# Pairwise field interaction: TensorE's unrolled program becomes one tile written out and a loop over seven

### Which function is being tuned?

```python
xi = x[:, IDX_I, :]
xj = x[:, IDX_J, :]
out = jnp.einsum('bpd,ped->bpe', xi, W) * xj      # 4096 x 496 x 64
```

### Which lines change?

TensorE's program is written by a Python function of a tile. It is called once with the constant tile 0, and once inside a loop that the engine itself runs for t = 1 to 7 with t in a register. The waits on `step_done` and `x_loaded` inside the loop compare with values worked out from t. The slot is now numbered by the step in the tile, which gives the same slots, since 128 steps are a multiple of four. The programs of the other engines are unchanged.

```diff
+    assert N_STEPS % PSUM_SLOTS == 0
 ...
         @block.tensor
         def _(pe):
-            for t in range(TILES):
+            def products_of_tile(t, first):
                 x_seen = w_seen = 0
                 for o, step in enumerate(STEPS):
-                    so_far = t * N_STEPS + o
-                    slot = so_far % PSUM_SLOTS
-                    if so_far >= PSUM_SLOTS:
-                        pe.wait_ge(step_done, so_far - PSUM_SLOTS + 1)
+                    slot = o % PSUM_SLOTS
+                    if not first or o >= PSUM_SLOTS:
+                        pe.wait_ge(step_done, t * N_STEPS + (o - PSUM_SLOTS + 1))
 ...
                     while x_seen <= max(lower, upper) // 2 // LOAD_SLABS:
-                        pe.wait_ge(x_loaded[x_seen], 16 * (t + 1))
+                        pe.wait_ge(x_loaded[x_seen], t * 16 + 16)
                         x_seen += 1
-                    while t == 0 and w_seen <= w_load_end[o]:
+                    while first and w_seen <= w_load_end[o]:
                         pe.wait_ge(w_loaded[w_seen], 16)
                         w_seen += 1
 ...
                     last.then_inc(step_ready, 1)
+
+            products_of_tile(0, True)
+            with pe.Fori(1, TILES) as t:
+                products_of_tile(t, False)
```

### What did one profiled run look like?

How to read it: one execution, slowest core, us unless ns; L and a number is a source line. 1 busy time by engine, 2 the same in 40 slices (tenths; PEclk the granted TensorE clock), 3 DMA queues, 4 the chain that set the end, 5 groups by cost and what they waited for, 6 DMA issues and landing times.

```text
span 1333.6 us, 9978 instructions
## 1 busy us (share of the span) xinstructions
PE 1159.3 (87%) x4096; PEld 314.0 (24%) x4096; DVE 1190.8 (89%) x1088; POOL 0.2 (0%) x4
## 2 busy tenths in 40 slices
PE   7999889888898888988898888989889898899980
PEld 2222222222222222222222222222222222222220
DVE  6999989999898889999899998989989999899990
POOL 0000000000000000000000000000000000000000
PEclk9999999999999999999999999999999999999995
DMA  9999999999999999999999999999999999999995
GB/s 381 428 431 429 426 430 431 429 430 427 430 426 425 430 426 429 426 429 427 427 427 428 428 426 429 429 426 428 427 427 429 427 427 427 428 430 427 427 428 228
DMA packets 46126, 562.43 MB, mean 422 GB/s; under 512 B 5120, under 2 KB 5120, under 8 KB 14336
## 3 DMA queue, kind: packets, MB, share of 16 engines
q1 hardware_dynamic: 35712, 520.11, 91.6%
q10 hardware_dynamic: 10368, 41.69, 7.7%
HBM read 41.68 MB, written 520.09 MB: 421 GB/s over the span
## 4 chain that ended last, share of the span: by engine, by line
DMA 73%; DVE 20%; issue 4%; PE 0%; ACTq 0%; DVEq 0%
DMA out_laid<-store_ring 73%; DVE store_ring L198 18%; DVE store_ring L194 2%; DMA w_t<-in_w 1%; PE products L227 0%; ACTq L162 0%; DVEq L120 0%
## 5 line engine op out<-in xcount | busy, mean ns | idle before, releaser
L227 PE MATMUL products<-x_t,w_t 64*128 64x512 f32 x4096 | 1159.3, 645 | 137.4 <-DVE store_ring L198 105.0
L198 DVE TENSOR_TENSOR store_ring<-products,x_t 128x1024 f32<-128x1024 f32 x960 | 1105.0, 1217 | 105.5 <-DMA out_laid<-store_ring 93.1
L227 PEld LDWEIGHTS products<-x_t,w_t 64*128 64x128 f32 x4096 | 314.0, 186 | 981.8 <-DVE store_ring L198 893.9
L194 DVE TENSOR_TENSOR store_ring<-products,x_t 64x512 f32<-64x512 f32 x128 | 87.9, 687 | 4.3 <-DMA out_laid<-store_ring 2.4
L251 POOL MEMSET const-bfloat16-1.0<- 128x1 bf16 x1 | 0.1, 102 | 0.0
L251 POOL MEMSET const-uint8-127<- 128x1 uint8 x1 | 0.1, 101 | 0.0
L251 POOL MEMSET const-float32-0.0<- 128x1 f32 x1 | 0.1, 99 | 0.2 <-issue 0.2
L251 POOL MEMSET const-float32-1.0<- 128x1 f32 x1 | 0.1, 98 | 0.0
## 6 DMA issues: line engine op xcount, KB each, us to landing
out_laid<-store_ring SPq DMA_DIRECT2D x248, 2048.0 KB, 36.6
x_t<-in_x ACTq DMA_DIRECT2D x64, 512.0 KB, 11.1
w_t<-in_w ACTq DMA_DIRECT2D x8, 992.0 KB, 28.4
```

The lines of the kernel that those rows point to most:

```text
L194: last = nc.vector.tensor_tensor(store_ring[half(h), at:at + COLS], products[half(h), slot, h * COLS:(h + 1) * COLS], x_t[half(h), m, :], ...
L198: last = nc.vector.tensor_tensor(store_ring[:, at:at + 2 * COLS].rearrange("p (q b) -> p q b", q=2), products[:, slot, :].rearrange("p (q ...
L227: last = nc.tensor.matmul(products[:, slot, banks[h] * COLS:(banks[h] + 1) * COLS], w_t[half(h), at:at + P], x_t[half(h), sender // 2, :], ...
```

### How long did it take before?

| | before |
|---|---|
| median of 3 runs | 1335.85 us (1335.71 to 1335.94) |
| profiled execution, own time | 1335.42 us |
| its span | 1333.6 us |
| TensorE matmul busy | 1159.3 us (87%) |
| VectorE busy | 1190.8 us (89%) |
| DMA, mean | 422 GB/s |

### What did the forecast say?

The prediction took transfers to HBM as the bound, with TensorE's added arithmetic and loop-edge stops hidden and at most 1.3 us returned by fewer fetches. Sum: 0 to within a microsecond or two, so 1,335.6 us, between 1,333.0 and 1,341.0.

### What happened to the run time?

About level: a run takes 0.15% more time than it did.

| | before | after |
|---|---|---|
| median of 20 runs, us | 1335.76 | 1337.82 |
| profiled execution, own time, us | 1335.42 | 1337.65 |
| its span, us | 1333.6 | 1335.9 |

The ratio is 1.0015 with a 95% interval of 1.0009 to 1.0021: 2.06 us slower, small but clear. The lowest of 20 runs after (1337.55) is above the highest before (1336.6).

A forecast was written before the change was run, and what follows sets the result against it.

The forecast's parts named there:

- The transfers to HBM set the pace: In the loop's stretch, DMA transfers bound the time: the store queue alone fills 91.6% of the 16 engines' span.
- Arithmetic of under 0.15 us per step disappears: On TensorE, a step takes 1.28 us with 1.13 busy, so register arithmetic within the free 0.15 us costs nothing.
- a stop of up to some 15 us at the loop's edge: At a taken branch, VectorE's roughly 15 us free per tile makes up the stop; seven queued stores keep DMA busy.
- A shorter program could return 1.3 us at most: TensorE's instruction fetch, 0.1% of DMA time, could save at most 1.3 us, only if the loop's body isn't fetched again.
- The strongest way to the other side: Register waits leave a 186 ns weight load uncovered per TensorE step: 1.32 us steps, 36 us more; slower overall given 0.19.

### Why was the prediction right in its range and wrong in its sum?

**The main cause.** The change makes TensorE execute some 900 more instructions, the register additions ahead of its waits, and in this kernel each executed instruction, on TensorE and on the otherwise idle GpSimd alike, costs the one DMA engine that finishes last about 2.2 ns (all these executions were recorded by the profiler). 904 more recorded instructions took 2.06 us, 2.28 ns each. Four other kernels show the same price:

| what was changed | instructions recorded, more or fewer | time, us | ns each |
|---|---|---|---|
| the loop on TensorE (the change) | +904 | +2.06 | 2.28 |
| the same register loop on the idle GpSimd, TensorE untouched | +911 | +1.70 | 1.87 |
| constant waits on GpSimd | +4,097 | +9.39 | 2.29 |
| fulfilled constant waits on TensorE, unrolled | +840 | +1.98 | 2.36 |
| bf16 matmuls, half of the matmul and weight-load records | -4,096 | -8.67 | 2.12 |

The engine, the kind of instruction and the place in the program differ; the count sets the time. Fetched bytes do not: the change fetched 24 packets of 16 KB fewer and was slower. In the run with constant waits on GpSimd these ran only in the second half of the kernel, and the last DMA engine lost time only there (0.92 us at store 100, 9.97 us at store 239).

**The luck in the range.** The forecast was 1,335.6 us, within 1,333.0 to 1,341.0, from a sum of nothing to within a microsecond or two. The time lay inside because the change adds only 904 instructions, not because a term allowed for them: with 4,097 more, constant waits on GpSimd, the kernel took 1345.23 us.

**"The transfers to HBM set the pace": right, but too coarse.** The forecast treated the 16 DMA engines as one resource with an average. The time ends on one of them: before the change it landed its part of the last store 12.3 us behind the second slowest engine, after it 15.1 us. From the 13th store on, the next store was issued at least 23 us before that engine had landed the one before, so it always had work queued, and what it is given besides is added to the time, however small its share of all 16.

**"Arithmetic of under 0.15 us per step disappears": the step that failed.** The forecast reasoned that TensorE has 0.15 us free in each step, so that register arithmetic there costs nothing. On TensorE it does disappear: an addition takes 32 ns, its busy time did not grow (1159.3 us before, 1155.3 after), and VectorE's wait for stored slots was 93.9 us against 93.1. But the sum priced an instruction only on the engine that executes it, and took zero for it elsewhere. The missing term is 904 times 2.28 ns.

**That a stop of up to some 15 us at the loop's edge would be made up: hardly put to the test.** The six branches that were taken took 0.21 to 0.23 us each and the last, which leaves the loop, 0.08 us; TensorE's matmuls ran through the first of them without a gap.

**"A shorter program could return 1.3 us at most": the condition came true and still nothing came back.** The loop's body was not fetched again, and the instruction queue q8 fell from 32 packets to 8. From store 60 on, the slowest engine of the kernel before shows no step where a fetch ran: the kernel after drifts from it by an even 0.01 us per store and strays from a straight line by less than 0.1 us, where one 16 KB packet at that engine's 27 GB/s would be a step of 0.6 us. The fetches were not that engine's work. A share of 0.1% of 16 engines is worth time only where it lies on the engine that ends last.

**The strongest way to the other side**, register waits that keep TensorE from queueing ahead at 1,372 us, did not happen: a step took 1.29 us, not 1.32 (1,556 matmul records, four to a step, from 500 to 1,000 us; 1,562 before), and the loop's register program cost 1.70 us of time when GpSimd ran it instead.

**What stays open.** Which way the cost takes to that engine isn't shown. The trace gives its packets no engine number: that it is the same engine at every store is inferred from its steady lag. The Trainium skill, "NOTIFIC — Programmer's Manual", sections 1.1 and 1.2, states that a notification block writes a 16-byte record into a ring in memory for each reported event, an instruction's start or retirement among them; a stream of such writes competing with that one engine would fit, and no run here shows it. Every execution here was recorded with its span, so whether one that isn't recorded pays the same was not tried; the price holds for recorded executions only. The 0.36 us between the loop on TensorE and the loop on GpSimd are within the intervals and were not pursued.

### What carries over to other kernels?

In a kernel bound by DMA look at how its transfers end, not only at the mean: a tail at a sixteenth of the full rate means that one DMA engine ends last, and then small costs on that engine count in full, while a saving elsewhere, like the fetches here, may return nothing. In such a kernel count the instructions executed on all engines, the otherwise idle ones too: here 1,000 of them cost about 2.2 us in recorded executions. Rolling a program into a loop shortens what is fetched, not what is executed, and here nearly every register-valued wait added an instruction (889 additions for 896 waits on `step_done`).

### What was not expected of the hardware?

- One of 16 DMA engines ended 12.3 us behind the second slowest in 1,336, and this lag grew with the number of executed instructions: 4.7 us with 5,882 recorded, 12.3 with 9,978, 14.1 to 15.1 in the three kernels with 10,818 to 10,889, 17.6 with 14,075.
- An instruction on GpSimd that touches no data, a 43 ns wait on semaphores that were nearly all long fulfilled, cost as much DMA time (2.29 ns) as one on TensorE (2.36 ns).
- A loop body of some 1,160 instructions on TensorE was fetched once and ran seven times; its taken branch took about 0.2 us.
